# Side work of an attention and spiking MLP kernel laid out anew over its turns, with changes at the program's two ends

**Profiler page.** How to read it: one execution, slowest core, us unless ns; L and a number is a source line. 1 busy time by engine, 2 the same in 40 slices (tenths; PEclk the granted TensorE clock), 3 DMA queues, 4 the chain that set the end, 5 groups by cost and what they waited for, 6 DMA issues and landing times.

```text
span 2506.2 us, 67856 instructions
## 1 busy us (share of the span) xinstructions
PE 2425.4 (97%) x25532; PEld 1015.3 (41%) x25532; DVE 1529.3 (61%) x2573; ACT 2004.6 (80%) x2129; POOL 729.3 (29%) x681
## 2 busy tenths in 40 slices
PE   5999999999999999999999999999999999999996
PEld 2334344443444434344343444434444344443443
DVE  5456565666656676566765656666566765667664
ACT  3888788787888878788787887878888787887885
POOL 5123221333222333222332223332123332223420
PEclk8999999999999999999999999999999999999999
DMA  4011120211202021030211202112020210302200
GB/s 123 30 49 56 36 86 18 66 40 47 75 18 78 28 61 60 19 103 11 58 55 35 87 19 65 40 48 74 19 78 27 61 61 18 103 10 58 73 18 28
DMA packets 61504, 127.63 MB, mean 51 GB/s; under 512 B 15873, under 2 KB 17154, under 8 KB 58754
## 3 DMA queue, kind: packets, MB, share of 16 engines
q1 hardware_dynamic: 61186, 123.25, 15.9%
HBM read 89.11 MB, written 34.08 MB: 49 GB/s over the span
## 4 chain that ended last, share of the span: by engine, by line
PE 90%; DVE 5%; issue 2%; ACT 2%; POOL 1%; DMA 0%; DVEq 0%; SPq 0%; POOLq 0%; ACTq 0%
PE acc L644 37%; PE scores L671 21%; PE aux L565 14%; PE aux L556 12%; PE aux L571 2%; PE aux L547 2%; ACT e L833 2%; PE aux L613 2%; DVE acc_t L995 1%; DVE q_hi L884 1%; PE aux L625 1%; DVE q_lo L886 1%; DVE r L943 0%; DVE res L1004 0%; DVE acc_t L993 0%
## 5 line engine op out<-in xcount | busy, mean ns | idle before, releaser
L833 ACT ACTIVATE e<-scores 128x1024 f32<-128x1024 f32 x2048 | 1960.8, 1025 | 440.8 <-PE scores L671 435.7
L644 PE MATMUL acc<-e,v_ones 128*32 128x512 f32 (+1 forms) x10240 | 1013.3, 513 | 2.1 <-issue 1.4
L671 PE MATMUL scores<-query_stack,key_stack 49*128 49x512 f16 x4096 | 687.4, 383 | 16.2 <-ACT e L833 10.0
L1209 POOL TENSOR_TENSOR r_squared<-r 128x512 f32<-128x512 f32 x256 | 266.5, 1041 | 967.3 <-DVE r L943 954.1
L644 PEld LDWEIGHTS acc<-e,v_ones 128*32 128x32 f32 x10240 | 267.5, 109 | 449.8 <-issue 369.9
L565 PE MATMUL aux<-w_proj,h_t 64*128 64x256 f16 x6144 | 445.2, 270 | 4.0 <-issue 4.0
L556 PE MATMUL aux<-xn_t,w_fc 64*128 64x512 f16 x2976 | 439.5, 376 | 1.2 <-issue 1.2
L671 PEld LDWEIGHTS scores<-query_stack,key_stack 49*128 49x128 f16 x4096 | 164.2, 93 | 612.9 <-ACT e L833 508.0
L565 PEld LDWEIGHTS aux<-w_proj,h_t 64*128 64x128 f16 x6144 | 335.1, 94 | 107.8 <-issue 5.1
L1212 POOL TENSOR_TENSOR h_t<-r_squared,h_t 128x512 f16<-128x512 f32 x256 | 309.9, 1211 | 39.5 <-POOL r_squared L1209 3.6
L974 DVE STREAM_TRANSPOSE acc_t<-acc 128x512 f32<-128x512 f32 x128 | 91.4, 714 | 276.9 <-PE acc L644 276.6
(11 more groups left out here) (74 smaller groups left out, 1028.0 us busy)
## 6 DMA issues: line engine op xcount, KB each, us to landing
key_stack<-q_scratch SPq DMA_DIRECT2D x384, 64.0 KB
query_stack<-q_scratch SPq DMA_DIRECT2D x384, 64.0 KB
x_tok<-x SPq DMA_DIRECT2D x16, 1024.0 KB, 5.0
x_out<-x SPq DMA_DIRECT2D x32, 512.0 KB, 4.0
out<-x_out SPq DMA_DIRECT2D x32, 512.0 KB, 2.7
q_scratch<-q_hi SPq DMA_DIRECT2D x32, 256.0 KB
q_scratch<-q_lo SPq DMA_DIRECT2D x32, 256.0 KB
query_stack<-c_scratch SPq DMA_DIRECT2D x128, 4.0 KB
```

Source lines behind the costliest of these rows:

```text
L644: ins = nc.tensor.matmul(acc[STRIP * n:STRIP * (n + 1), cols], v_ones[:, j, G * g + n, :], e[:, tile, n % 2, cols], start=j == 0 and low = ...
L671: return nc.tensor.matmul(bank, key_stack[base:base + 49, at, j * P:(j + 1) * P], query_stack[base:base + 49, at, half * HALF:(half + 1) * ...
L833: nc.scalar.activation(e[:, tile % NE, :, :], scores[tile % 2][:, :, :], ACT.Exp, scale=4.0 if exact else SCORE_SCALE).then_inc(s.exp_done, 1)
L1209: nc.gpsimd.tensor_tensor(r_squared[:, :], tile, tile, ALU.mult).then_inc(s.rsq_set, 1)
```

**Starting point.**

| what | value |
|---|---|
| median of 3 runs | 2507.78 us (2506.93 to 2508.77) |
| the profiled execution, its own time | 2508.03 us |
| its span | 2506.2 us |
| TensorE busy | 2425.4 us, 97% of the span |
| ScalarE busy | 2004.6 us, 80% |
| VectorE busy | 1529.3 us, 61% |
| GpSimd busy | 729.3 us, 29% |
| mean granted clock of TensorE | 0.993 of full speed |
| first scores of batch 0 | 49.56 us |
| first scores of batches 1, 7, 9 and 15 | 203.88, 1117.13, 1421.63, 2334.49 us |

**Task.**

```python
def _L0_attn_ref(x, Wq, Wp, bp):                     # x: (16, 1024, 256), 16 heads of 16
    xh = x.reshape(B, N, NUM_HEADS, DIM_HEAD)
    q = jnp.einsum('bnhd,hed->bnhe', xh, Wq)
    scores = jnp.einsum('bnhe,bmhe->bhnm', q, q) / NORM      # NORM = 16 ** -0.5
    attn = jax.nn.softmax(scores, axis=-1)
    res = jnp.einsum('bhnm,bmhe->bnhe', attn, q)
    return res.reshape(B, N, D) @ Wp.T + bp

def _L0_ffn_ref(x, W_fc, W_proj):                    # W_fc: (1024, 256), W_proj: (256, 1024)
    h = jnp.square(jax.nn.relu(jnp.einsum('bsd,fd->bsf', x, W_fc)))
    y = jnp.einsum('bsf,df->bsd', h, W_proj)
    def step(mem, _):
        reset = spike_fn(mem - THRESHOLD)            # u > 0; THRESHOLD = 1
        mem_new = BETA * mem + y - reset * THRESHOLD # BETA = 0.9
        return (mem_new, spike_fn(mem_new - THRESHOLD))
    _, spks = jax.lax.scan(step, jnp.zeros_like(y), None, length=5)
    return jnp.sum(spks, axis=0) / 5

xn = _layernorm(x)                                   # eps 1e-5, no weights
out = x + _L0_attn_ref(xn, Wq, Wp, bp) * silu(_L0_ffn_ref(xn, W_fc, W_proj))
```

**Modification.** The third stretch gets 13 turns instead of 10, the second and the fourth 9 each instead of 11 and 10; the first keeps 9. The first two transposes stand a turn earlier, in turns 10 and 11. The plain groups of the third stretch are put in other turns, and Q and C get other banks. VectorE's spikes, gate, combine and LayerNorm steps get other due times, split_sums of pair 1 a later one, and ScalarE's second tanh a turn two earlier.

In batch 0 only FC 0 to 3 are made ahead of the scores, and FC 4 to 7 stand in turns 0 to 5, in other banks (bank_of); ScalarE does two of their relus, VectorE the others. ScalarE issues six of the fourteen loads of the first head group, in front of its relus. SyncE waits for the C rows' store only ahead of the loads that read it, and loads x of batch 1 right behind the first head group. In the end the halves of the last two PROJ groups that need no last sums stand ahead of these, and the last store goes in two halves.

```diff
+AHEAD = 4
...
-BANK = {FC: [k % KF % 3 for k in range(16)], Y: [1, 2, 1, 2], PROJ: [2, 0, 2, 0], XT: [0, 0, 2, 0], Q: [1, 2, 0, 0], C: [1, 2]}
+BANK = {FC: [k % KF % 3 for k in range(16)], Y: [1, 2, 1, 2], PROJ: [2, 0, 2, 0], XT: [0, 0, 2, 0], Q: [0, 2, 2, 1], C: [1, 0]}
...
-PLAIN = [(XT, 2, 0, 0), (XT, 3, 1, 0), (Q, 0, 2, 0), (Q, 1, 3, 0), (Q, 2, 4, 0), (Q, 3, 4, -1), (C, 0, 5, 0), (C, 1, 6, 0)]
+PLAIN = [(XT, 2, 0, 0), (XT, 3, 1, 0), (Q, 0, 1, -1), (Q, 1, 3, 0), (Q, 2, 3, -1), (Q, 3, 5, 0), (C, 0, 5, -1), (C, 1, 7, 0)]
...
+def bank_of(kind, k, first):
+
+    return (k + 2) % 3 if first and kind == FC and k < KF else BANK[kind][k]
...
-    return (0, 0, 12, 29, 40) if first else (0, 9, 18, 27, 36) if last else (0, 9, 20, 30, 40)
+    return (0, 4, 16, 29, 40) if first else (0, 9, 18, 27, 36) if last else (0, 9, 18, 31, 40)
...
-        early = [[], []]
-        second = [[(0, Y, 0), (0, Y, 1), (0, FC, 8)], [(0, Y, 1), (0, Y, 0), None]]
-    return [(early, [12] * 9), (second, [48, 48, 12] if first else [60, 48]),
+        early = [[(0, FC, k) for k in range(AHEAD, KF)], [None] + [(0, FC, k) for k in range(AHEAD, KF - 1)]]
+        second = [[(0, Y, 0), (0, FC, 8), (0, Y, 1)], [(0, FC, 7), (0, Y, 1), (0, Y, 0)]]
+    return [(early, [12] * len(early[0])), (second, [60, 48]),
...
-            whole = [(XT, k, (8 if first else 11) + k) for k in range(2)]
+            whole = [(XT, k, (6 if first else 10) + k) for k in range(2)]
...
-    ahead = [(0, FC, k) for k in range(KF)] if first else []
+    ahead = [(0, FC, k) for k in range(AHEAD)] if first else []
...
                     wait_apart(sp, s.q_out, b * 64 + 64)
-                    wait_apart(sp, s.c_out, b * 16 + 16)
...
+                    wait_apart(sp, s.c_out, b * 16 + 16)
+                    for odd, base in enumerate(BASES):
                         sp.dma_start(query_stack[base + 32:base + 33, at, :],
...
-                for g in range(NG):
+                load_stack(0, 0, (0, 1) if exact else (0,))
+                load_x(1)
+                for g in range(1, NG):
                     load_stack(0, g)
...
-                store_out(B - 1, 1)
-                sp.wait_ge(s.out_done, B * 32)
+                for part in range(2):
+                    sp.wait_ge(s.comb_set, (B - 1) * 4 + 3 + part)
+                    sp.dma_start(out_v[B - 1, :, 4 + 2 * part:6 + 2 * part, :], x_out[:, 2 * part:2 * part + 2, :]).then_inc(s.out_done, 16)
+                sp.wait_ge(s.out_done, B * 32 + 16)
...
+                for (kind, k), free in zip(TAIL, ((s.y_set, B * 4), (s.s_set, (B - 1) * 4 + 2))):
+                    if not exact:
+                        pe.wait_ge(*free)
+                        pe.wait_ge(s.res_set, (B - 1) * 8 + 6)
+                        tail_pair(k, 0)
                 sums(B - 1, 2 * STEPS - LAG, 2 * STEPS)
...
+                        pe.wait_ge(s.res_set, B * 8)
+                        tail_pair(k, 1).then_inc(s.pe_done[PROJ], 1)
...
-                    for k in range(KF):
+                    act.wait_ge(s.q_out, 64)
+                    for dst, src in stack_parts(1, slice(0, G // 2)):
+                        act.dma_start(dst, src).then_inc(s.stack_in[0], 16)
+                    for k in range(2):
                         relu_ahead(k)
...
-                        tasks = [(-2, 4), (-1, 17)] + tasks
+                        tasks = [(-2, 4), (-1, 15)] + tasks
...
-                            (14.6, spikes, (b - 1, 3, (0, 1))), (15.6, spikes, (b - 1, 3, (2, 3, 4))), (18.6, gate, (b - 1, 3)),
-                            (9.6, combine, (b - 1, 2)), (19.2, combine, (b - 1, 3)))]
+                            (13.3, spikes, (b - 1, 3, (0, 1))), (14.3, spikes, (b - 1, 3, (2, 3, 4))), (17.2, gate, (b - 1, 3)),
+                            (9.6, combine, (b - 1, 2)), (17.3, combine, (b - 1, 3)))]
...
-                        (stats_at, stats_by), (apply_at, apply_by) = ((2.0, 0.4), (5.4, 0.35)) if first else ((4.4, 0.55), (9.3, 0.5))
+                        (stats_at, stats_by), (apply_at, apply_by) = ((0.6, 0.3), (3.0, 0.3)) if first else ((4.0, 0.5), (8.6, 0.4))
...
-                                wait_for = {-1: 1.1, 1: 0.8, 3: 3.4 if not last else 1.0, 5: 2.3}[unit]
+                                wait_for = {-1: 1.1, 1: 0.8, 3: 3.9 if not last else 1.0, 5: 2.3}[unit]
```

More of the change, by code:

```diff
@@ L173, in plan @@
                     at += COLUMNS[kind]
-        opened = {pair[1][0]} if n != 1 or not first else set()
+        opened = {pair[1][0]}
         for at, rows, group, i in sorted(pieces):
@@ L388, in emptied, with stack_parts @@
                     XT: (s.xnt_set, b * 4 + (k + 1)), Q: (s.qlo_set, b * 4 + (k + 1)), C: (s.c_set, b * 2 + (k + 1))}[kind]
+        def stack_parts(odd, at):
+            parts, base = q_scratch.rearrange("(i w) s e n -> w s e i n", w=2)[odd], BASES[odd]
+            return [(stack[base + row:base + row + DH, at, :], parts[part, :, at, :])
+                    for stack, order in ((key_stack, (0, 0, 1)), (query_stack, (0, 1, 0))) for row, part in zip((0, 16, 33), order)]
         block = ctx.enter_context(nc.Block())
@@ L455, in load_stack @@
                             for half in range(NH):
-                                sp.dma_start(q_rows[half][base:base + DH, at, :], rows[:, :, half * HALF:(half + 1) * HALF]) \
+                                sp.dma_start(q_rows[half][BASES[odd]:BASES[odd] + DH, at, :], rows[:, :, half * HALF:(half + 1) * HALF]) \
                                     .then_inc(s.stack_in[g], 16)
                             continue
-                        parts = q_scratch.rearrange("(i w) s e n -> w s e i n", w=2)[odd]
-                        for stack, order in ((key_stack, (0, 0, 1)), (query_stack, (0, 1, 0))):
-                            for row, part in zip((0, 16, 33), order):
-                                sp.dma_start(stack[base + row:base + row + DH, at, :], parts[part, :, at, :]) \
-                                    .then_inc(s.stack_in[g], 16)
+                        for dst, src in stack_parts(odd, at):
+                            sp.dma_start(dst, src).then_inc(s.stack_in[g], 16)
+                    if exact:
+                        return
+                    wait_apart(sp, s.c_out, b * 16 + 16)
+                    for odd, base in enumerate(BASES):
                         sp.dma_start(query_stack[base + 32:base + 33, at, :],
@@ L515, in body @@
                         load_checks()
-                    if not last:
+                    if not last and not first:
                         load_x(b + 1)
@@ L572, in half_piece, with tail_pair @@
                                             start=begins and i == 0, stop=ends and i == 11)
+                def tail_pair(k, pair):
+                    for t in range(2):
+                        col = (2 * k + t) % 4 * P
+                        ins = product(aux[BANK[PROJ][k]][:, t * D:(t + 1) * D], lambda x: res16[:, x, 1, pair, col:col + P],
+                                      lambda x: w_p16[:, x, pair, :], pair == 0 and t == 0, pair == 1 and t == 1)
+                    return ins
                 def half_ready(b, kind, k):
-                    return s.half_done[kind], b * COUNT[kind] + (k + 1 - (KF if kind == FC else 0))
+                    return s.half_done[kind], b * COUNT[kind] + (k + 1 - (AHEAD if kind == FC else 0))
                 def whole_group(b, parity, kind, k, bank):
@@ L724, in bank_free @@
                         offset, kind, k = group
-                        bank = BANK[kind][k]
+                        bank = bank_of(kind, k, first and offset == 0)
                         before, of, which = holder[bank]
@@ L738, in side @@
                             bank_free(piece[:3])
-                        bank = aux[BANK[kind][k]]
+                        bank = aux[bank_of(kind, k, first and offset == 0)]
                         if rows is None:
@@ L1105, in body @@
                     for (offset, kind, k), at in ends.items():
-                        bank = aux[BANK[kind][k]]
+                        bank = aux[bank_of(kind, k, first and offset == 0)]
                         if kind == FC:
-                            tasks.append((at, relu, (b, k, bank, first and not exact and k < KF)))
+                            tasks.append((at, relu, (b, k, bank, first and not exact and k < 2)))
                         if kind == Y and (last or k < 2):
@@ L1111, in body @@
                         if kind == PROJ:
-                            tasks.append((usual(31.9) if offset == 0 and k == 1 else at + 0.005, add_bias, (b + offset, k, bank)))
+                            tasks.append((usual(32.05) if offset == 0 and k == 1 else at + 0.005, add_bias, (b + offset, k, bank)))
                         if kind == XT:
@@ L1238, in body @@
                     if not last:
[L1239 removed]
+                        tasks.append((2.8 if first else 8.6, inv_std, (b + 1,)))
```

24 lines of the change are left out of this document (12 added, 12 removed).

**Predicted.** TensorE's order was taken to set the time. Savings of 25.2 (fourteen batches), 7.5 (start), 0.8 (first batch), 0 (last batch) and 0.8 (end) sum to 34.3 us, giving a median of 2473.5, range 2464 to 2489.

**Effect.** The edit saved 1.2% of the run time.

| what | before | after |
|---|---|---|
| median of 4 runs | 2508.28 us (2506.93 to 2509.22) | 2478.60 us (2477.86 to 2479.95) |
| ratio, 95% interval | | 0.9883 (0.9867 to 0.9899) |
| the profiled execution, its span | 2508.03, 2506.2 us | 2479.95, 2478.1 us |
| first scores of batch 0 | 49.56 us | 42.31 us |
| batch 0 (from first scores to first scores) | 154.32 | 153.23 |

A forecast was written before the change was run, and what follows sets the result against it.

The forecast's parts named there:

- The price rule: TensorE turns: three tiles 3.26 us to ten side-work columns, 0.107 per further one; four tiles 4.18; 0.43 more before four-tile turns.
- XT3's ring: Steady batches: XT3 takes bank 0 from fc8, 2.9 us after XT2's last transpose; slack nought, costing at most 0.2 us.
- 1.06 for the wait: Steady batch: Q3's 1.06 us idle on q_lo goes through its new bank and the later split_sums.
- 0.7 for layout: Steady batch: redistributed side work takes 150.1 us by the rule against 150.8 for the old order, worth 0.7 us.
- the chain that was written down: Start: ScalarE's loads, relus, h_t, then VectorE's w_p split and reductions give first scores at 42.1 us, 7.5 us earlier.
- 5 for the clock: Batch 0: TensorE still pauses at 41 us, so a low clock on dense fc turns costs 5 us, bounds 0 and 9.
- 1.3 for the sums' split in turn 26: Batch 0: split_sums now is late for PROJ0 in turn 26, about 1.3 us.
- The last batch keeps its turns: Last batch: no change in time, 0 us, bounds 1 either way.
- (B): Steady batches: the wait moves to XT0, XT3 or a q group; 1.06 us a batch gives back 14.8: 2488; chance 0.16.
- (E): Steady batches: fc13 or C0 waits for the same q_split instead of Q3, only layout gains: 2487; chance 0.03.
- (C): Start gives nothing: ScalarE's issues cost more than SyncE's or dense turns fall to half clock; 25.2 only: 2482.5; chance 0.16.
- (D): Second stretch: a late LayerNorm factor from GpSimd stalls TensorE 3.3 us in each batch, making it slower: 2520; chance 0.03.

The follow-up runs named there:

- b_due: The kernel before with the sums' split of pair 1 due 0.5 turns later in batches 1 to 14 alone; 2491.79 us, 15.3 saved.
- b_steady: The kernel before with the change's stretches, turns, banks and due times in batches 1 to 14 only; 2483.26 us, ratio 0.9904.
- b_split: The kernel before with the sums' split of pair 1 due 0.5 turns later in all batches but the last; 2495.97 us.
- a_fix: The changed kernel with two VectorE due times mended: batch 0's spikes behind the taking of the sums, the last batch's weight reductions ahead of it; 2472.36 us.

**Why the prediction was right, and where it wasn't.**

It gave 2473.5 us in a range from 2464 to 2489; 2478.6 was measured, 29.7 us less instead of 34.3.

**The price rule and the steady batches: right.** 300.9 for two batches, 300.95 measured, and turn by turn: none of the 31 turns from 9 to 39 of batch 7 is more than 0.07 us from its forecast. The 2.9 us of XT3's ring held with no wait, but barely: fc8's h_t ends at 1171.92 and XT3 starts at 1171.98. The split into parts was right as well, 1.06 for the wait (1.15 by b_due) and 0.7 for layout with 0.2 for the odd pieces, less 0.1 for new waits (0.8 together, 0.62 measured). The prediction put the order of VectorE's list and the bank side by side as the cause; the runs show that the order alone takes the wait away in the old layout.

**The start: right in its time, in part lucky in what it saves.** 42.1 predicted, 42.31 measured, by the chain that was written down. The 7.3 us are against one execution of the kernel before; in three others of the same start (b_steady, b_split, b_due) the first scores stood at 47.47 to 48.28, but their turns 0 and 1 together took 0.0 to 0.6 us more. Start and batch 0 together give 8.3 us, as predicted (203.88 to 195.54), and against b_steady and b_due (202.35, 203.06) 6.8 and 7.5.

**The first batch: right by sum, wrong by term.** 153.5 predicted, 153.23 measured, by luck. Above the rule stood 5 for the clock, 1.3 for the sums' split in turn 26 and 0.6 for VectorE's order. Measured are 1.4 in turns 0 and 1 together and 5.1 in turn 26. In turn 1 the half clock does cost 2.6 us, but turn 0, which has no sums to make, took 2.42 instead of the rule's 3.91. The step that failed is turn 26: I looked at what PROJ 0 waits for, the sums' split, and not at the taking of the sums, behind which TensorE's own sums stand. PROJ 0 waited for nothing (res is done at 140.86, its first piece starts at 141.28), and the sums waited 3.15 us. Spikes moved earlier in the steady order moved in front of the taking of the sums in batch 0, whose turns are mapped from the same numbers. The clock in turn 1 differs from run to run: in the nine traces of kernels with ScalarE's loads the turn took 4.50 us six times and 7.1 to 7.4 three times, with the same instructions in it. Where it took 4.50, turn 6 took 5.70 instead of 4.72, TensorE now waiting for h_t, so the half clock costs 1.6 us net (from a_fix's waits, then the window from 46 to 50 us, the changed kernel and a_fix):

```profile
PE aux L581 <- POOL h_t L1247: 1.2, 1, 1.2
```

```profile
46.00:50.00 4.00, 4.00 (x22) 1.28 (x22) 3.96 (x6) 2.74 (x4) 3.71 (x3) 0.50 0.77 122
```

```profile
46.00:50.00 4.00, 4.00 (x42) 1.59 (x38) 3.97 (x6) 3.60 (x5) 3.71 (x3) 1.00 0.68 116
```

**Batches 1 to 14: 25.2 predicted, 20.7 measured.** The steady turns gave 24.3; 3.6 went to turn 39 of batch 14, to the exit's pause. With turn 0 of batch 15 the exit costs 4.6 us against 1.6 before, 1.5 of the difference by the longer pause (2.73 against 1.25) and the rest mostly by the half clock (the four traces that kept the full clock there have 2.7 to 3.1). The sum left the exit out: it took it as unchanged without a reason. The pause of before was in its trace, and I hadn't asked what it was and whether it would stay as it is.

**The last batch: 0 predicted, 1.05 us slower measured**, 0.05 outside the bounds. "The last batch keeps its turns" was true of TensorE and not of VectorE, whose due times there are mapped through the steady stretches: 2.0 us went in turn 18, for the reductions. Another 1.1 went in turn 5, behind a gap of 2.88 us in VectorE's program that no wait explains (1.73 in the kernel before), and 0.7, 0.7 and 0.65 came back in turns 4, 26 and 0; why is not shown. VectorE's gap in the changed kernel:

```profile
2319.47 1.31 DVE L1039 STREAM_TRANSPOSE res<-acc_t 128x512 f16<-128x512 f16 x2 [2.88 <-issue]
```

**The end: 0.8 predicted, 0.1 measured**, in the bounds. The clock was at half again for the 12 matmuls, which took 2.74 us where 1.3 stood at full clock in the prediction.

**Rivals.** (B) and (E) didn't happen: no idle time of TensorE above 0.5 us in a steady batch. (C)'s half clock in the dense turns came in three of nine executions, at 1.6 us net. (D): the ring over GpSimd's factor held; VectorE waited 3.63 us for the factor (0.81 before), TensorE never for what hangs on it.

**What to carry to other kernels.**

In an engine that takes tasks from one sorted list, ask first what stands ahead of the task that frees the waited-for buffer: here one number, half a turn, was worth 15.3 us, about half of a change of dozens. Where first and last iterations take their due times by a mapping from the steady ones, an edit of the steady list reorders them too; check each engine's order there, and above all the tasks on which the main loop's own buffers hang. A layout's price can be worked out to 0.1 us a batch from a few turns with and without side work, but the pieces that occur once (start, exit of the loop, end) need to be read one by one.
